# Four layers on two lanes: queries and keys moved in halves, second-layer products by pairs of units, a new order of steps

### Which function is being tuned?

```python
# per batch row: x, ctx are 128 x 256
x = L0(x, ctx)   # q,k,v projections; 32 heads of 8, 8 kv heads; softmax(q k / sqrt(8) + mask) v; Wo; + x; layer norm
x = L1(x, ctx)   # 16 heads of 8 over 256 keys (tokens and channels swapped); mean and sqrt(E[v^2] - mean^2) of attention;
                 # out = (instance_norm(x) * std + mean) * mask
x = L2(x, ctx)   # k, v from layer_norm(ctx); 16 heads of 16; softmax; Wo; x + tanh(gate) * out
x = L3(x, ctx)   # RWKV-like: token shift, five mixes, r, k, v, w, g projections,
                 # scan over 128 tokens of an 8 x 8 state per head; group norm; Wo; + x;
                 # layer norm; x + sigmoid(xr Wr) * (relu(xk Wk)^2 Wv)
return x
```

### What was edited?

In the first and third layers, queries and keys are turned four blocks of 128 columns at a time, mostly into two banks, and each half is copied to SBUF by a VectorE instruction of its own, with its own semaphore count; in the second layer the queries are treated so, once by halves and once (with the maxima beside them) by the blocks that the first and the later units read. The second layer's products are made for two units at a time, eight groups in place of four, and ScalarE waits for them by pairs. The transfer of `FQ` is made in two parts, and the first projection has a wait for each; `CXT` is transferred ahead of the mask of lane 0. A load of ScalarE's table behind the last root of lane 1 is dropped, so that the next function that wants that table loads it. The orders of all four engines are new; the one of TensorE has 21 dummies where it had 52, and one where it had five between the first step of lane 0 and that of lane 1.

```diff
 ORDER = {
-    "pe": "0wwwww1w0010010010ww1000101001wwwww0010w0001010001001w01w000111001110w10w011w01w0w1101w00w111w01001101ww00w1001wwww010010101000010w0101010www11wwwww101ww11111011111001111101w110001w0ww10w0110100001101011101www101000001000101010011011110010110100010101110110111011w010w0111",
...
+    "pe": "0w100100101010010100001010ww01w00w00101000100101w000111001110ww0w10011011w101001110101010100w10100001w010001001001000101000010110011111011111111111111w1111101w0w00w0w101010101000101011011101ww101000001000101001011011110011001011100011010101111w01w10100111",
...
+        HALVES = (range(4), range(4, 8))
+        EVENS = ((0, 1, 4, 5), (2, 3, 6, 7))
...
-            sp.dma_start(FQ[:, :, :], first_q).then_inc(wq0_in, 16)
+            for n, landed in enumerate((wq0_in, wq0b_in)):
+                sp.dma_start(FQ[:, n, :], first_q[:, n, :]).then_inc(landed, 16)
             sp.dma_start(FKV[:, :, :], first_kv).then_inc(w0_in, 16)
+            sp.dma_start(CXT[:, :, :], turned).then_inc(cxt_in, 16)
             lane_masks(0)
-            sp.dma_start(CXT[:, :, :], turned).then_inc(cxt_in, 16)
             lane_masks(1)
...
-                def turn_packed(k, src):
+                def turn_packed(k, src, half=None, parts=HALVES):
                     dst = bank(k).bitcast(F16)
-                    for n in range(8):
+                    for n in range(8) if half is None else parts[half]:
                         last = pe.transpose(dst[:, P * n:P * n + P], src[:, P * n:P * n + P], IDH[:, :])
                     return last
...
-                project(bank(2)[:, 0:D], [CXT[:, NC + n, :] if c else FQ[:, n, 0:P] for n in range(NC)], [FQ[:, n, P:P + D] for n in range(NC)],
-                        bias=row("bq0")).then_inc(sem["proj0"], 1)
+                mm(bank(2)[:, 0:D], CXT[:, NC, :] if c else FQ[:, 0, 0:P], FQ[:, 0, P:P + D], start=True, stop=False)
+                pe.wait_ge(wq0b_in, 16)
+                mm(bank(2)[:, 0:D], CXT[:, NC + 1, :] if c else FQ[:, 1, 0:P], FQ[:, 1, P:P + D], start=False, stop=False)
+                pe.wait_ge(bias_in, 16)
+                mm(bank(2)[:, 0:D], ONES[:, :], row("bq0"), start=False, stop=True).then_inc(sem["proj0"], 1)
...
-                turn_packed(0, flat(QN0[:, c, :, :])).then_inc(sem["qt0_t"], 1)
+                for half in range(2):
+                    turn_packed((2, 0)[half], flat(QN0[:, c, :, :]), half).then_inc(sem["qt0_t"], 1)
                 yield bank(1)
                 pe.wait_ge(sem["lo0"], at("lo0", 2))
-                open_banks(2, 3).then_inc(sem["opened"], 1)
-                turn_packed(1, KN0[:, c, :, :, :].rearrange("p a g b -> p (a g b)")).then_inc(sem["kt0_t"], 1)
-                yield
-
-                pe.wait_ge(sem["qt0_sb"], at("qt0_sb", 1))
-                pe.wait_ge(sem["kt0_sb"], at("kt0_sb", 1))
-                open_banks(0, 1).then_inc(sem["opened"], 1)
-                yield
+                for half in range(2):
+                    turn_packed((3, 1)[half], KN0[:, c, :, :, :].rearrange("p a g b -> p (a g b)"), half).then_inc(sem["kt0_t"], 1)
+                yield
+
+                for half in range(2):
+                    pe.wait_ge(sem["kt0_sb"], at("kt0_sb", half + 1))
+                    pe.wait_ge(sem["qt0_sb"], at("qt0_sb", half + 1))
+                    open_banks(2 - 2 * half, 3 - 2 * half).then_inc(sem["opened"], 1)
+                    yield
...
-                turn_packed(2, flat(QN1[:, c, :, :])).then_inc(sem["m1_t"], 1)
+                for half in range(2):
+                    turn_packed((2, 3)[half], flat(QN1[:, c, :, :]), half, EVENS).then_inc(sem["m1_t"], 1)
...
-                def products1(tt_):
-                    pe.wait_ge(sem["exp_done1"], 4 * tt_ + 4)
+                def products1(two):
+                    tt_, j0 = two // 2, 2 * (two % 2)
+                    pe.wait_ge(sem["exp_done1"], 2 * two + 2)
                     for half in range(2):
-                        for jj in range(4):
+                        for jj in (j0, j0 + 1):
...
                 pe.wait_ge(sem["m1_sb"], at("m1_sb", 1))
                 scores1(0)
+                yield
+                scores1(1)
+                yield
+                scores1(2)
+                yield
+                scores1(3)
                 yield bank(2)[:, D:2 * D]
-                scores1(1)
-                yield bank(2)[:, D:2 * D]
-                scores1(2)
-                yield bank(2)[:, D:2 * D]
-                scores1(3)
+                products1(0)
                 yield bank(2)[:, D:2 * D]
                 scores1(4)
                 yield bank(2)[:, D:2 * D]
                 scores1(5)
                 yield bank(2)[:, D:2 * D]
-                products1(0)
+                products1(1)
...
-                products1(3)
+                products1(6)
+                yield
+                products1(7)
...
-                turn_packed(0, flat(QN2[:, c, :, :])).then_inc(sem["qt2_t"], 1)
-                yield bank(1)
+                for half in range(2):
+                    turn_packed(half, flat(QN2[:, c, :, :]), half).then_inc(sem["qt2_t"], 1)
+                yield
                 K2 = 3 * HD2 + 1
-                pe.wait_ge(sem["qt2_sb"], at("qt2_sb", 1))
-                pe.wait_ge(sem["x2_sb"], at("x2_sb", 1))
                 for tg in range(2):
+                    pe.wait_ge(sem["qt2_sb"], at("qt2_sb", tg + 1))
+                    if tg == 0:
+                        pe.wait_ge(sem["x2_sb"], at("x2_sb", 1))
                     for k in range(4):
                         for r in range(2):
                             rows_ = slice(QB2 * r, QB2 * r + K2)
                             last = mm(bank(2 - 2 * tg + r)[:, P * k:P * k + P], QT[rows_, c, 4 * tg + k, :], KT[rows_, c, 4 * tg + k, :],
                                       start=True, stop=True)
                     last.then_inc(sem["max_scores2"], 1)
-                yield
+                    yield
...
-                turn_packed(0, flat(QN2[:, c, :, :])).then_inc(sem["m2_t"], 1)
+                for half in range(2):
+                    turn_packed((0, 3)[half], flat(QN2[:, c, :, :]), half).then_inc(sem["m2_t"], 1)
...
-                        act.wait_ge(sem["pv_done1"], (u - 8) // 4 + 1)
+                        act.wait_ge(sem["pv_done1"], (u - 8) // 2 + 1)
...
-                        act.wait_ge(sem["pv_done1"], 2)
+                        act.wait_ge(sem["pv_done1"], 4)
...
                 reciprocal_root(2)
-                if c == 1:
-                    table(TANH_EXP)
                 yield
...
-                dve.wait_ge(sem["qt0_t"], at("qt0_t", 1))
-                dve.tensor_copy(flat(QT[:, c, :, :]), bank(0).bitcast(F16)).then_inc(sem["qt0_sb"], 1)
-                yield
-                dve.wait_ge(sem["kt0_t"], at("kt0_t", 1))
-                dve.tensor_copy(flat(KT[:, c, :, :]), bank(1).bitcast(F16)).then_inc(sem["kt0_sb"], 1)
+                def copy_half(tile, k, half, ready, done, turned=None):
+                    dve.wait_ge(sem[ready], at(ready, turned or half + 1))
+                    dve.tensor_copy(flat(tile[:, c, 4 * half:4 * half + 4, :]), bank(k).bitcast(F16)[:, 4 * P * half:4 * P * half + 4 * P]).then_inc(sem[done], 1)
+
+                copy_half(QT, 2, 0, "qt0_t", "qt0_sb")
+                yield
+                copy_half(KT, 3, 0, "kt0_t", "kt0_sb")
+                yield
+                copy_half(QT, 0, 1, "qt0_t", "qt0_sb")
+                yield
+                copy_half(KT, 1, 1, "kt0_t", "kt0_sb")
...
-                dve.wait_ge(sem["m1_t"], at("m1_t", 1))
-                dve.tensor_copy(flat(QT[:, c, :, :]), bank(2).bitcast(F16)).then_inc(sem["m1_sb"], 1)
-                yield
+                for k in range(2):
+                    dve.wait_ge(sem["m1_t"], at("m1_t", k + 1))
+                    dve.tensor_copy(QT[:, c].rearrange("p (a t) q -> p a (t q)", a=2)[:, :, D * k:D * k + D],
+                                    bank(2 + k).bitcast(F16).rearrange("p (a x) -> p a x", a=2)[:, :, D * k:D * k + D]).then_inc(sem["m1_sb"], 1)
+                    yield
```

More of the change, by code:

```diff
@@ L64 @@
 ORDER = {
-    "pe": "0wwwww1w0010010010ww1000101001wwwww0010w0001010001001w01w000111001110w10w011w01w0w1101w00w111w01001101ww00w1001wwww010010101000010w0101010www11wwwww101ww11111011111001111101w110001w0ww10w0110100001101011101www101000001000101010011011110010110100010101110110111011w010w0111",
-    "act": "00101000010010010010101000011010110011011111101110000000000000001011111101101111111011010101110000001111010101010000100010111100111101011010110011",
-    "pool": "01011010000001011101110",
-    "dve": "0000001100010001000010010010101100111101111100111000000011001000001100111110101001011111111111110000000011110110101000101111100100000101011010010110100010011100001110101010111011101100100100110101011101001101111",
```

(67 more changed lines are left out.)

### What did one profiled run look like?

How to read it: one execution, slowest core, us unless ns; L and a number is a source line. 1 busy time by engine, 2 the same in 40 slices (tenths; PEclk the granted TensorE clock), 3 DMA queues, 4 the chain that set the end, 5 groups by cost and what they waited for, 6 DMA issues and landing times.

```text
span 158.0 us, 3136 instructions; the slowest of 8 cores (155.4 to 158.0 us)
## 1 busy us (share of the span) xinstructions
PE 136.8 (87%) x1228; PEld 89.8 (57%) x1228; DVE 114.1 (72%) x250; ACT 98.2 (62%) x204; POOL 31.9 (20%) x64
## 2 busy tenths in 40 slices
PE   6799898999988979897998669678999999998780
PEld 1585454555644535333354446556889787995670
DVE  6039999856579998993025798553977999997770
ACT  2157789987994536787997516477674594604720
POOL 8601000000100010005840000000605854212300
PEclk9999999999999999999999999999999999999997
DMA  5999995000000000000000000000000000000001
GB/s 142 197 326 368 239 293 181 6 4 2 0 4 0 0 0 4 0 0 4 0 0 4 0 0 4 0 0 2 4 2 2 0 0 0 4 0 0 0 33 37
DMA packets 3749, 7.36 MB, mean 47 GB/s; under 512 B 1075, under 2 KB 2323, under 8 KB 3478
## 3 DMA queue, kind: packets, MB, share of 16 engines
q1 hardware_dynamic: 3444, 7.12, 15.6%
q10 hardware_dynamic: 290, 0.04, 0.2%
HBM read 6.89 MB, written 0.26 MB: 45 GB/s over the span
## 4 chain that ended last, share of the span: by engine, by line
PE 46%; DVE 27%; ACT 16%; issue 5%; DMA 3%; ACTq 0%
PE PB L361 14%; DVE NM L1398 11%; ACT PROB L879 6%; PE PB L385 4%; PE PB L802 3%; PE PB L739 3%; DMA FQ<-in_first_q 3%; PE PB L589 3%; PE PB L582 2%; ACT PB L866 2%; ACT OTT L866 2%; ACT L874 2%; PE PB L480 2%; PE PB L390 2%; PE PB L768 2%
## 5 line engine op out<-in xcount | busy, mean ns | idle before, releaser
L879 ACT ACTIVATE PROB<-PB 128x512 f32<-128x512 f32 x56 | 31.0, 596 | 6.4 <-PE PB L582 3.9
L1398 DVE TENSOR_REDUCE NM<-PB 128x4 f32<-128x1024 f32 x16 | 18.6, 1218 | 0.2 <-PE PB L565 0.2
L857 PE MATMUL PB<-OPEN 128*128 128x512 bf16 (+1 forms) x52 | 14.6, 360 | 1.4 <-DVE OPEN L1239 1.4
L866 ACT ACTIVATE PB<-M 128x512 f32<-128x512 f32 (+1 forms) x18 | 14.0, 787 | 2.3 <-DVE NM L1304 1.8
L866 ACT ACTIVATE QN<-PB 128x512 f16<-128x512 f32 (+1 forms) x10 | 6.0, 597 | 11.0 <-PE PB L361 5.7
L1215 POOL TENSOR_TENSOR PROB<-PROB,XNT 128x256 f32<-128x256 f32 x8 | 5.7, 734 | 31.1 <-DVE PROB L1511 31.1
L874 ACT ACT_TABLE_LOAD x7 | 9.0, 1283 | 3.2 <-issue 3.1
L866 ACT ACTIVATE OTT<-PB 128x512 f32<-128x512 f32 (+1 forms) x16 | 8.2, 514 | 4.3 <-PE PB L480 2.0
L1220 POOL TENSOR_TENSOR PROB<-PROB,OTT 128x512 f32<-128x512 f32 x6 | 8.1, 1351 | 13.1 <-DVE PROB L1538 8.7
L361 PE MATMUL PB<-PROB,W 128*128 128x128 f32 (+2 forms) x72 | 10.4, 283 | 0.1
L1538 DVE TENSOR_TENSOR_SCAN PROB<-WS,PROB 128x512 f32<-128x512 f32 x8 | 10.2, 1283 | 0.1
(11 more groups left out here) (230 smaller groups left out, 310.2 us busy)
## 6 DMA issues: line engine op xcount, KB each, us to landing
W<-in_wall SPq DMA_DIRECT2D x1, 2272.0 KB
W<-in_wall SPq DMA_DIRECT2D x1, 1024.0 KB, 8.5
SEL<-in_sel SPq DMA_DIRECT2D x1, 640.0 KB
XC<-in_xc_in SPq DMA_DIRECT2D x2, 256.0 KB, 6.9
FQ<-in_first_q SPq DMA_DIRECT2D x1, 384.0 KB, 4.3
FKV<-in_first_kv SPq DMA_DIRECT2D x1, 256.0 KB, 4.1
M<-in_masks SPq DMA_DIRECT2D x2, 128.0 KB, 5.9
CXT<-in_turned SPq DMA_DIRECT2D x1, 256.0 KB, 6.9
```

Source lines behind the costliest of these rows:

```text
L857: mm(free, OPEN[:, 0:P], OPEN[:, 0:free.shape[-1]], start=True, stop=True)
L866: return act.activation(o, a, ACT.Copy, scale=scale)
L879: return act.activation(o, a, ACT.Exp, **more)
L1398: dve.tensor_reduce(NM[:, c, 16 * a + 8 * p:16 * a + 8 * p + 8].rearrange("p (t u) -> p u t", u=4)[:, j0:j0 + 2, :], pair(2 * (n % 2)).rea ...
```

### What were the times without the change?

| what | value |
|---|---|
| median of 3 runs | 159.54 us (158.31 to 159.8) |
| the profiled execution's own time | 159.82 us |
| its span, slowest core (core 1) | 158.0 us; the cores 155.4 to 158.0 |
| TensorE busy | 136.8 us (87%) |
| VectorE busy | 114.1 us (72%) |
| ScalarE busy | 98.2 us (62%) |
| GpSimd busy | 31.9 us (20%) |
| chain that ended last | PE 46%, DVE 27%, ACT 16%, issue 5%, DMA 3% |
| mean granted TensorE clock | 0.994 to 1.000 on the 8 cores |

### Did it help?

Run time went up by 3.6%.

| | kernel before | changed kernel |
|---|---|---|
| median | 159.25 us (4 runs, 158.31 to 159.8) | 165.84 us (4 runs, 164.35 to 168.97) |
| ratio | | 1.0357, 95% interval 1.0293 to 1.0422 |
| spans of the profiled execution's cores | 155.4 to 158.0 us | 156.1 to 167.2 us |
| lowest mean granted clock of a core there | 0.994 | 0.929 |
| TensorE busy, slowest core | 136.8 us | 149.2 us |

The account below looks back on a forecast made before the run. No single engine was taken to bound the kernel; its chain hops between engines. Gains of 1.5, 0.5, 0.5 and 0.8 us (3.3) less 0.7 and 0.2 gave 2.4 us off 159.5: 157.1 us, range 154.3 to 160.0.

Parts of the forecast that it names:

- The clock: TensorE falling to 1.2 GHz for some 3 us of work between layers: 3 us on top, 161.3 us; slower chance 0.10.
- Its other way: At the kernel's start, TensorE's clock rising later with fewer dummies; part of the same 3 us loss, to 161.3 us.
- Most dummies filled idle time: TensorE's 31 dummies left out: most filled idle time, but some stood on the chain, so 0.8 us gained in all.
- The products by pairs: End of the second layer: last product group covers two units, not four; about half of 1.07 us goes, 0.5 us gained.
- Halved copies: VectorE's copies of turned queries: halving lets TensorE start earlier, 0.3 us per place, about five on the chain, 1.5 us gained.
- the split transfer: First transfer at the start, in two parts: two of four passes run ahead, later transfers issue slightly later; 0.5 us gained.
- about ten more copies per lane: On VectorE: fixed parts of the added copies, partly handed on by its chain of maxima, cost 0.7 us.
- The table load: Dropped load on ScalarE comes back ahead of a hyperbolic tangent near the end, where lane 0 waits: 0.2 us lost.

### Why was the prediction wrong?

The main cause: TensorE has less to do in the first 25 us, because ten of the 31 dummies left out stood there and because the new order makes the engine wait in places of its own. Its granted clock then falls to the 1.2 GHz level for 3 to 10 us in the first layer on some of the eight cores, and the slowest core is the time. The changed kernel took 165.84 us against 159.25. Over four executions 13 of its 32 cores had a mean clock below 0.98, and the median of the slowest core's span was 164.0 us; in the kernel before it was 5 of 104 cores and 157.7 us. Leaving out ten dummies of the kernel before in its first 25 us, and changing nothing else, gave a median of 163.82 us and falls from 24 us on. Putting work into the idle places up to 28 us of the changed kernel, which keeps all of its other parts, removed every fall before 48 us in its trace and brought it to 161.94 us, against 158.89 us of the kernel before beside it. The dummies are not all of it: putting back the five at the start (164.34 us), or three at 24 us with seven small matmuls at 15 us (166.19 us), left falls on 15 of 40 cores each. No run put back just the ten.

- **The clock.** The prediction named this as the strongest way to a slower time, at 161.3 us, with a chance of 0.10. The mechanism was the right one; the place, the chance and the size were not. It expected the fall in the idle places between layers; it came inside the first layer, from 19 us on, with pauses under 1 us. It counted some 3 us; a core with one fall (24 to 34 us at 0.50) took 160.3 us against 156.1 us for one without, so 4.2 us. And it priced one core: eight cores have their own falls, each of the four executions had two to four cores with them, and the slowest core of the traced one had three falls (167.2 us). Its other way, a clock that rises later at the start, came as well: with the five dummies at the start put back into the changed kernel, the cores at full clock took 156.1 us in place of 156.9 us.
- **"Most dummies filled idle time", so leaving them out gains 0.8 us.** This is the step that failed. The dummies in idle time held the clock, and no gain from leaving out dummies shows: the cores that kept the clock took 155.9 us in the kernel before, 155.9 us without the five at the start and 156.1 us without ten. Those five could go from the kernel before: without them it took 158.75 us, 0.9969 of its time, with no core below 0.995.
- **The products by pairs, 0.5 us gained.** The sign was wrong. A group of four units took 1.07 us with 16 instructions, a group of two took 1.06 us with 8; the products' busy time went from 8.6 to 16.6 us. Four units write four different sets of 32 partitions and run side by side, two leave half of them idle for the same time. With groups of four put back the two cores that kept the clock took 154.8 and 155.1 us, against 156.9 us on average with the pairs, so the pairs cost about 2.0 us. The Trainium skill (TensorEngine Tiling (Array Packing), Key Properties) says that different tiles of the array can load weights and multiply in parallel; the two times above agree.
- **Halved copies, 1.5 us gained, and the split transfer, 0.5 us.** No gain from the transfer is left at VectorE's first maximum in lane 0. TensorE's first pass on `FQ` began at 3.4 to 3.9 us on the eight cores in place of 4.0 to 5.5, but the maximum began at 14.5 us on average (13.3 to 16.4) in place of 13.9 (13.1 to 14.4). What comes behind did gain at first: from that maximum to lane 0's copy of the second layer's queries with the maxima beside them it took 45.34 us (core 1) in place of 46.21 (core 3 of the kernel before), 0.9 us less; core 2 and core 1 of the two kernels give the same. From there to lane 1's corresponding copy it took 13.22 us in place of 12.34: the maxima of lane 1, 9.23 us without a pause before, now had one of 0.30 us behind the products. With groups of four put back these 13.22 us were 12.18 us on a core at full clock. At the third layer's first query copy the changed kernel was 1.1 us behind (76.80 against 75.71 us from the first maximum). No run separates the copies from the transfer and the lane order. On the other side the prediction counted about ten more copies per lane; VectorE's instructions went from 250 to 264, seven per lane.
- **The table load, 0.2 us lost.** The traces point the other way, though no run tests it alone. On core 3 of the kernel before and core 1 of the changed kernel, which both kept the clock, the picture is this: before, the 1.28 us load of ScalarE's table stood between the last root of lane 1 and the scaling behind it, 1.52 us from one to the other (146.41 to 147.93 us); now the scaling comes 1.18 us after the root (147.22 to 148.40 us) and the load behind it. The changed kernel was 0.81 us behind when lane 1's last normalization began (147.46 against 146.65 us) and 0.26 us when the last piece of the result did (153.62 against 153.36 us). Lane 0 did wait, its last piece came 0.77 us later (152.34 against 151.57 us), but lane 1 ends the kernel.

At full clock the whole change thus costs 1.0 us: cores at 0.995 or more average 156.9 us against 155.9 us in the kernel before. The other 5.6 us of the 6.6 us come with the falls. If the 2.0 us of the pairs and the 0.8 us of the start add up, all the rest gained about 1.8 us, an estimate from these runs.

### What carries over to other kernels?

Dummy matmuls in idle time are not free to remove: before one goes, look at the granted clock of every core, stretch by stretch, and take the slowest of all cores: here 13 of 32 cores had a mean clock below 0.98, two to four in each of the four executions. An order of work found by shortening one core's chain must therefore keep TensorE occupied in every stretch; how much is enough, no run here measures. And matmuls that fill a quarter of the array each should be issued in whole sets of four; a group of two took 1.06 us here, one of four 1.07 us.

### What did the runs show of the hardware?

- The clock fell although TensorE was not idle for as much as 1 us at a time: on core 3 of the changed kernel matmuls were busy 6.13 of the 8 us from 14 us on and the clock fell at 24 us; the same work on core 1, which did not fall, was busy 6.12 us, and the longest pause was 0.91 us on both. The Trainium skill (TensorE: Matmul & The Clock Gate, A second HAM failure mode: psum-queue depth-cycling) describes a kernel whose small, frequent pauses between groups of matmuls made the clock swing between its two levels; these traces agree in that only pauses of under 1 us came ahead of the falls.
- Of cores with the same program, some fell and others did not, and they did so at different times: in one execution of the changed kernel the first fall began at 19 us on core 7, at 20 us on core 5 and at 24 us on cores 0 and 3, and four cores had none.
- A costly form can hold the clock up. The pairs doubled the products' time, and in the trace no core but one fell between 40 and 100 us; with groups of four in the same order all eight fell between 62 and 100 us and the time rose from 165.84 to 171.63 us, though the cores that kept the clock were 2.0 us faster.
- With the five dummies at the start left out, some cores reached the full rate later, in the changed kernel but not in the kernel before. In the changed kernel two passes of 256 columns took 1.06 us at 9.8 us on core 5 and 0.59 us at 8.4 us on core 1, and the first maxima of lane 0 began at 16.37 and 13.52 us; the granted clock in the profile reads 1.00 at both.
